# Moving two of four casting weight gathers behind the weight pairs in a mixture-of-experts loop

## The chip, the cores and the metric

The kernel runs on the 8 cores of one Trainium2 chip. Each core works on one of 8 batch entries (2048 tokens of 1024 values) with its own copy of every weight; the cores exchange nothing. The metric is the device time of the slowest core, in microseconds (us); less is better.

## The reference

Per batch entry, `xn = layernorm(x)`, and then

```
out = x + attention(xn) + moe(xn)
attention: 16 heads of 64, qkv = xn @ qkv_w.T + qkv_b, softmax(q k.T / 8) v, projection proj_w, proj_b
moe:  gate = xn @ gate_w + gate_b              (8 experts)
      top 2 experts of each token, softmax of the two gate values as weights
      expert e: gelu(xn @ w1[e] + b1[e]) @ w2[e] + b2[e]   (1024 -> 4096 -> 1024)
```

All inputs are float32. One expert's w1 and w2 are 8.4 million values, 33.6 MB in float32. The core holds one expert at a time.

## The kernel before

The kernel has three stages: layer norm, routing, attention and projection; then the experts; then a last pass that adds the two expert outputs of each token. The change is in the expert stage.

Routing sorts the 4096 (token, expert) pairs by expert into `NB` = 39 blocks of 128 rows, each of one expert, so a core goes through the 8 experts in order, some 3 to 6 blocks each, and changes expert 7 times. For a block the hidden dimension is cut into `NCK` = 16 chunks of 256. TensorE (`tensor_program`) goes through steps of one chunk: a wait for the chunk's weights, 16 matmuls with w1 (line 560, "F1"), then the 4 matmuls with w2 (line 574, "F2") of the chunk two steps earlier (`LAG` = 2). ScalarE does the gelu between them (line 676), and after the last chunk VectorE evicts the block (line 980) and SyncE stores it.

A chunk's weights are a [128, 4096] bf16 tile. They come in two ways, both issued by GpSimd (POOL) and both in the software DMA queue (q0 of the profile):

- Chunks 0 to 3 (`NALT` = 4) come by `fetch_cast` (line 1062): two indirect gathers a chunk, one of the w1 half and one of the w2 half, each 128 rows of 2048 values, read as float32 (8 KB a row) and written as bf16 (4 KB a row). Their tiles are doubled: `wck` for even blocks, `wodd` for odd ones. So they can be fetched a whole block ahead.
- Chunks 4 to 15 come as six pairs of chunks (`NPAIR` = 6) by `fetch_pair` (line 1067): one indirect gather of 128 rows of 16 KB, already bf16 (they were converted into DRAM during attention). Their tiles `wpair` stand once, so a pair can be fetched when the block before has done its F2 with it.

A gather whose weights are in the tile already moves nothing: its index is set out of bounds and the rows are dropped. For a pair that is so where block b has the expert of block b - 1 (`nidx`); for a casting gather, where block b has the expert of block b - 2, the last one in that tile (`nidx2`). So when block B is the first of a new expert, three sets move data: the casting gathers of block B, those of block B + 1, and the pairs of block B. All the others only count their semaphores up.

The order of issue is written out in `gpsimd_program`, lines 1093 to 1100. Iteration b issues, in this order, the casting gathers of block b + 1, chunk by chunk behind `f2_mm` of chunk 0, 1, 2, 3 of block b - 1, and then the pairs of block b, each behind the F2 of its second chunk of block b - 1. So iteration b runs while TensorE is in block b - 1. Before the loop, the prologue fetches block 0 and the casting gathers of block 1. TensorE waits for `s_w` or `s_wodd` before the F1 of chunks 0 to 3 (both halves must have landed) and for `s_wp` before the first chunk of each pair. The first block of a new expert is called B below.

Of the kernel before, what the change touches and what calls it, by code (L numbers as in the profile page):

```python
# [24 lines left out]
NB = 2 * S // BT + E - 1  # L25
# [3 lines left out]
NALT = 4  # L29
# [17 lines left out]
def build_program():  # L47
# [110 lines left out]
    def chunk(b, c):  # L158

        if c < NALT:  # L160
            return wodd[c] if b % 2 == 1 else wck[c]
        return wpair[(c - NALT) // 2][:, (c - NALT) % 2 * 4096:((c - NALT) % 2 + 1) * 4096]
# [830 lines left out]
    def gpsimd_program(e):  # L993
# [65 lines left out]
        def fetch_cast(b, c):  # L1059
            sem = s_wodd[c] if b % 2 == 1 else s_w[c]  # L1060
            for k in range(2):
                e.indirect_dma_start(chunk(b, c)[:, k * 2048:(k + 1) * 2048], None, d_we[c][k],  # L1062
                                     bass.IndirectOffsetOnAxis(ap=nidx2[:, b:b + 1], axis=0),
                                     bounds_check=last, oob_is_err=False).then_inc(sem, 16)

        def fetch_pair(b, p):
            e.indirect_dma_start(wpair[p][:, :], None, d_ws[p],  # L1067
                                 bass.IndirectOffsetOnAxis(ap=nidx[:, b:b + 1], axis=0),
                                 bounds_check=last, oob_is_err=False).then_inc(s_wp[p], 16)
# [21 lines left out]
        fetch_pair(0, NPAIR - 1)  # L1091

        for b in range(1, NB):
            for c in range(NALT):
                if b + 1 < NB:
                    e.wait_ge(sm["f2_mm"], NCK * (b - 1) + c + 1)
                    fetch_cast(b + 1, c)
            for p in range(NPAIR):
                e.wait_ge(sm["f2_mm"], NCK * (b - 1) + NALT + 2 * p + 2)
                fetch_pair(b, p)  # L1100
        for i in range(4):
            e.wait_ge(s_ys[i], 16 * ((NB - i + 3) // 4))
        for tt in range(NT):
# [7 lines left out]
    with nc.Block() as blk:  # L1111
        blk.sync(sync_program)
        blk.tensor(tensor_program)
        blk.scalar(scalar_program)
        blk.vector(vector_program)
        blk.gpsimd(gpsimd_program)
# [71 lines left out]
```

## Time and profile before

| what | value |
|---|---|
| median of 3 runs (lowest, highest) | 2667.22 us (2664.95, 2675.88) |
| profiled execution, first to last instruction of its slowest core (core 0) | 2676.8 us |
| the other 7 cores in it | 2545.7 to 2665.4 us |
| TensorE matmul, weight load | 2146.4 us (80%), 1326.1 us (50%) |
| ScalarE, VectorE, GpSimd | 1154.1, 862.8, 686.6 us |
| software DMA queue q0 | 286.08 MB, 62.1% of the 16 DMA engines' span |

The profile gives one span for the execution and no other time beside it; the span is 9.6 us above the median of the timed runs and 0.9 us above the highest of them.

How to read it: the page gives shares of the whole span. Asked of a stretch, the trace answers with the same views for that stretch. In the view of windows a row is: the stretch and its length in us; busy us and instructions of PE (matmul), PEld (weight load), DVE, ACT and POOL; the granted TensorE clock (1.00 is 2.4 GHz, 0.50 is 1.2 GHz); the mean share of the 16 DMA engines that was busy; and GB/s. In the timeline a row is: start and length in us, engine, line, operation, output<-input, count, and in brackets the idle time before it and what ended it. In the groups by line a row ends in busy us, mean ns of one, and the idle time of the engine before them with what ended it. Waits are: us in total, times, longest us. A GpSimd DMA instruction's length is the time to issue it; its data move later.

### The profile page before, as it was taken

Reading aid. Unit: us, or ns where it says so; the run is one execution under the profiler, and the core shown is the slowest. Engines: PE = TensorE matmul, PEld = TensorE weight load, DVE = VectorE, ACT = ScalarE, POOL = GpSimd, SP = SyncE. Lnnn points to the kernel's source line nnn. Section 1 sums busy time; section 2 is a strip of 40 time slices with the busy share of each in tenths; the row PEclk is TensorE's granted clock in tenths of the full one; section 3 lists DMA queues with packets and bytes.
Section 4 is the critical chain, followed back from the end, with each engine's and each line's share of the span. In section 5 each row is a group of like instructions: output and inputs, shape, how many; then the busy total and the mean of one; then the engine's idle time right before and its main releaser. Section 6 shows DMA issues by size and latency. Waiting matters only on the chain.

```text
span 2676.8 us, 55277 instructions; the slowest of 8 cores (2545.7 to 2676.8 us)
## 1 busy us (share of the span) xinstructions
PE 2146.4 (80%) x20538; PEld 1326.1 (50%) x20538; DVE 862.8 (32%) x985; ACT 1154.1 (43%) x2582; POOL 686.6 (26%) x695
## 2 busy tenths in 40 slices
PE   3888708888888899767989989989898888979960
PEld 2324304444444455423666666656566666656640
DVE  4278607777777698311000000000000000000015
ACT  4557607777777788700222323222232232323320
POOL 1200041001111010002443424434344343434323
PEclk9999858899888898888999989999999999999985
DMA  6999969999999999978493580957638383581029
GB/s 200 138 150 149 138 172 123 112 120 113 119 121 109 111 110 111 153 265 216 90 223 92 101 240 21 174 170 145 203 67 236 95 218 97 100 244 22 13 82 303
DMA packets 143518, 379.27 MB, mean 142 GB/s; under 512 B 61865, under 2 KB 62745, under 8 KB 137122
## 3 DMA queue, kind: packets, MB, share of 16 engines
q0 software_dynamic: 109952, 286.08, 62.1%
q1 hardware_dynamic: 28306, 79.43, 9.6%
q10 hardware_dynamic: 5008, 10.22, 1.3%
q8 instruction: 179, 2.93, 0.5%
q14 instruction: 73, 0.60, 0.1%
HBM read 1080.66 MB, written 146.28 MB: 458 GB/s over the span
## 4 chain that ended last, share of the span: by engine, by line
PE 69%; DMA 15%; issue 8%; ACT 5%; DVE 2%; SPq 0%; POOL 0%; ACTq 0%; DVEq 0%; POOLq 0%
PE pg L560 19%; PE pg L574 18%; PE pg L412 12%; DMA wpair<-ws,nidx 10%; PE pg L390 6%; PE pg L423 5%; PE pg L379 4%; ACT prob L652 2%; PE pg L344 2%; DMA xin<-x 2%; DMA xf<-x 2%; PE pg L523 1%; ACT k L621 1%; ACT q L621 1%; DVE mqparts L890 1%
## 5 line engine op out<-in xcount | busy, mean ns | idle before, releaser
L676 ACT ACTIVATE hb<-pg,b1k 128x128 bf16<-128x128 f32 x1248 | 385.4, 364 | 945.8 <-PE pg L560 754.1
L890 DVE TENSOR_REDUCE mqparts<-pg 128x2 f32<-128x1024 f32 x512 | 613.8, 1221 | 261.5 <-PE pg L392 256.9
L652 ACT ACTIVATE prob<-pg 128x512 bf16<-128x512 f32 x1024 | 581.7, 596 | 184.3 <-PE pg L423 93.1
L560 PE MATMUL pg<-xT,wpair 128*128 128x128 bf16 x7488 | 531.8, 224 | 141.5 <-DMA wpair<-ws,nidx 74.7
L560 PEld LDWEIGHTS pg<-xT,wpair 128*128 128x128 bf16 x7488 | 477.9, 101 | 279.5 <-issue 184.5
L412 PE MATMUL pg<-q,k 128*128 128x512 bf16 (+1 forms) x1024 | 425.7, 416 | 180.8 <-ACT prob L652 175.2
L574 PE MATMUL pg<-wpair,hb 128*128 128x512 bf16 x1872 | 500.9, 390 | 8.8 <-issue 8.2
L1067 POOL DMA_INDIRECT wpair<-ws,nidx x234 | 231.9, 991 | 756.0 <-PE pg L574 602.8
L423 PEld LDWEIGHTS pg<-v_sb,prob 128*128 128x128 bf16 x4096 | 250.8, 104 | 110.1 <-issue 47.0
L423 PE MATMUL pg<-v_sb,prob 128*128 128x65 bf16 x4096 | 284.3, 203 | 0.0
L412 PEld LDWEIGHTS pg<-q,k 128*128 128x128 bf16 (+1 forms) x1024 | 101.9, 100 | 342.6 <-issue 335.3
L980 DVE CAST yo<-pg 128x1024 bf16<-128x1024 f32 x39 | 47.8, 1225 | 673.3 <-PE pg L574 673.3
L574 PEld LDWEIGHTS pg<-wpair,hb 128*128 128x128 bf16 x1872 | 167.6, 100 | 131.8 <-issue 26.9
L971 DVE COPY xT<-pg 128x1024 bf16<-128x1024 bf16 x39 | 27.0, 692 | 603.8 <-PE pg L537 443.6
L390 PE MATMUL pg<-k,q 64*128 64x512 bf16 x512 | 211.1, 412 | 9.6 <-DVE mqparts L890 6.1
L392 PE MATMUL pg<-k,q 64*128 64x512 bf16 x512 | 211.6, 413 | 0.0
L1062 POOL DMA_INDIRECT wck<-w,nidx x160 | 158.3, 989 | 193.7 <-ACT prob L652 105.2
L1062 POOL DMA_INDIRECT wodd<-w,nidx x152 | 150.3, 989 | 184.6 <-PE pg L528 100.2
L379 PE MATMUL pg<-xnT,wqkbf 128*128 128x512 bf16 x512 | 187.9, 398 | 2.0 <-ACT q L621 1.1
L390 PEld LDWEIGHTS pg<-k,q 64*128 64x128 bf16 x512 | 47.8, 93 | 112.9 <-issue 96.8
L1006 POOL DMA_DIRECT2D ws<-wp x24 | 18.3, 801 | 288.2 <-ACT prob L652 156.5
L1054 POOL DMA_INDIRECT b1k<-b1r,widx x39 | 36.9, 946 | 208.1 <-ACT prob L652 206.9
(127 smaller groups left out, 1449.8 us busy)
## 6 DMA issues: line engine op xcount, KB each, us to landing
ws<-wp POOLq DMA_DIRECT2D x24, 4096.0 KB, 243.0
xd<-zero ACTq DMA_DIRECT2D x1, 9984.0 KB, 236.4
xl<-xd SPq DMA_DIRECT2D x39, 256.0 KB
ys<-yo SPq DMA_DIRECT2D x39, 256.0 KB
xring<-x SPq DMA_DIRECT2D x16, 512.0 KB, 6.4
stg<-wqk SPq DMA_DIRECT2D x16, 512.0 KB, 18.0
xin<-x SPq DMA_DIRECT2D x16, 512.0 KB, 5.3
x<-x1o SPq DMA_DIRECT2D x16, 512.0 KB, 3.1
```

What stands on the lines that cost most here:

```text
L379: ins = e.matmul(bank, wqkbf[q % 2][:, dt * 256 + which * 128:dt * 256 + which * 128 + 128], xnT_r[:, dt, n4 * 512:(n4 + 1) * 512], start= ...
L390: e.matmul(half(n % 2, 1), q0[q % 3][0:64, qt * 128:(qt + 1) * 128], k0[q % 3][0:64, kn * 512:(kn + 1) * 512], start=True, stop=True)
L392: e.matmul(half(n % 2, 0), q1[q % 3][64:128, qt * 128:(qt + 1) * 128], k1[q % 3][64:128, kn * 512:(kn + 1) * 512], start=True, stop=True). ...
L412: e.matmul(half(2, u % 2), kk[q % 3][0:rows, kt * 128:(kt + 1) * 128], qq[q % 3][0:rows, qc * QC:(qc + 1) * QC], start=True, stop=True).th ...
L423: ins = e.matmul(half(3, 0)[:, qt * 65:qt * 65 + 65], prob[u % NPR][:, qt * 128:(qt + 1) * 128], v_sb[:, vo:vo + 65], start=(kt == 0 and q ...
L560: ins = e.matmul(f1[s % NF1][:, f * BT:(f + 1) * BT], chunk(b, c)[:, f * 1024 + dt * 128:f * 1024 + (dt + 1) * 128], xT[b % 2][:, dt * 128 ...
L574: ins = e.matmul(half(2 + b % 2, hh), hb[(s - LAG) % NHB][:, f * BT:(f + 1) * BT], chunk(b, c)[:, w2 + hh * 512:w2 + hh * 512 + 512], star ...
L652: e.activation(prob[u % NPR][:, :], half(2, u % 2), AF.Exp, bias=0.0, scale=1.0 / 8.0).then_inc(sm["exp"])
L676: e.activation(hb[s % NHB][:, f * BT:(f + 1) * BT], f1[s % NF1][:, f * BT:(f + 1) * BT], AF.Gelu, bias=b1k[:, 2 * s + f:2 * s + f + 1], sc ...
L890: e.reduce_max(parts[:, :, qt, kn], pg[n % 2][:, :].rearrange("p (h c) -> p h c", h=2), AX.X).then_inc(sm["red"])
L1062: e.indirect_dma_start(chunk(b, c)[:, k * 2048:(k + 1) * 2048], None, d_we[c][k], bass.IndirectOffsetOnAxis(ap=nidx2[:, b:b + 1], axis=0), ...
L1067: e.indirect_dma_start(wpair[p][:, :], None, d_ws[p], bass.IndirectOffsetOnAxis(ap=nidx[:, b:b + 1], axis=0), bounds_check=last, oob_is_er ...
```

## The change

The loop over the casting gathers is cut in two. Chunks 0 and 1 of block b + 1 stay where they were; chunks 2 and 3 are issued at the end of iteration b, behind the six pairs. The two waits on `f2_mm` that stood before chunks 2 and 3 go, as the last pair's wait is for a later count. The prologue, the tiles, the indices and the other engines' programs are the same.

```diff
         for b in range(1, NB):
-            for c in range(NALT):
+            for c in range(NALT // 2):
                 if b + 1 < NB:
                     e.wait_ge(sm["f2_mm"], NCK * (b - 1) + c + 1)
                     fetch_cast(b + 1, c)
             for p in range(NPAIR):
                 e.wait_ge(sm["f2_mm"], NCK * (b - 1) + NALT + 2 * p + 2)
                 fetch_pair(b, p)
+            for c in range(NALT // 2, NALT):
+                if b + 1 < NB:
+                    fetch_cast(b + 1, c)
```

## Rows read from the trace of the kernel before

**Rows 1.** Spans and granted clock of the cores.
```profile
core 0: 2676.8 us, clock 0.909
core 1: 2665.4 us, clock 0.911
core 7: 2613.0 us, clock 0.913
```
**Rows 2.** The page's chain that ended last, by line, share of span.
```profile
PE pg L560 19%; PE pg L574 18%; PE pg L412 12%; DMA wpair<-ws,nidx 10%; PE pg L390 6%; PE pg L423 5%; PE pg L379 4%; ACT prob L652 2%; PE pg L344 2%; DMA xin<-x 2%; DMA xf<-x 2%; PE pg L523 1%; ACT k L621 1%; ACT q L621 1%; DVE mqparts L890 1%
```
**Rows 3.** Waits of PE, core 0, 1300 to 2460 us (all seven switches).
```profile
PE pg L560 <- DMA wpair<-ws,nidx: 72.5, 32, 4.5
```
**Rows 4.** Groups by line, shapes apart, 1245 to 2590 us: F1 of chunks 0-3.
```profile
L560 PE MATMUL pg<-xT,wck 128*128 128x128 bf16 x1280 | 86.6, 222 | 1.1 <-DVE xT L971 1.1
L560 PE MATMUL pg<-xT,wodd 128*128 128x128 bf16 x1216 | 80.3, 219 | 0.0
```
**Rows 5.** The chain in order of time at the first switch: start, us, what.
```profile
1381.61 34.72 DMA wpair<-ws,nidx
...
1416.57 1.05 PE pg L560 x16
...
1421.94 1.05 PE pg L560 x16
```
**Rows 6.** Timeline of POOL at the first switch, core 0.
```profile
1324.91 0.99 POOL L1062 DMA_INDIRECT wck<-w,nidx  x1 [0.78 <-PE pg L574]
...
1335.45 0.99 POOL L1062 DMA_INDIRECT wck<-w,nidx  x1 [0.30 <-issue]
...
1353.61 0.99 POOL L1067 DMA_INDIRECT wpair<-ws,nidx  x1 [2.52 <-PE pg L574]
1355.38 0.99 POOL L1062 DMA_INDIRECT wodd<-w,nidx  x1 [0.78 <-PE pg L574]
...
1365.24 0.99 POOL L1062 DMA_INDIRECT wodd<-w,nidx  x1 [0.30 <-issue]
...
1385.12 0.99 POOL L1067 DMA_INDIRECT wpair<-ws,nidx  x1 [2.53 <-PE pg L574]
```
**Rows 7.** Windows at the first switch, core 0.
```profile
1324.00:1350.00 26.00, 24.49 (x284) 17.98 (x283) 0.69 (x1) 7.95 (x26) 11.99 (x13) 1.00 0.94 184
1350.00:1356.50 6.50, 6.50 (x75) 4.62 (x73) 1.23 (x1) 2.50 (x8) 2.96 (x3) 1.00 0.22 61
1356.50:1383.00 26.50, 24.53 (x276) 17.52 (x274) 0.69 (x1) 8.06 (x26) 11.88 (x12) 1.00 1.01 163
1383.00:1422.00 39.00, 27.98 (x263) 19.42 (x261) 1.92 (x2) 8.12 (x26) 11.86 (x12) 0.87 0.98 339
```
**Rows 8.** Windows of block B + 1's eight gathers: core 0's first, its seven summed.
```profile
1357.10:1384.20 27.10, 25.13 (x276) 17.64 (x273) 0.69 (x1) 8.67 (x28) 11.45 (x12) 1.00 1.02 168
...
sum 179.70, PE 164.56 PEld 118.33 DVE 4.84 ACT 52.89 POOL 74.29; mean PE 23.51 PEld 16.90 DVE 0.69 ACT 7.56 POOL 10.61
```
**Rows 9.** Windows of block B's eight gathers, the seven of core 0 summed.
```profile
sum 162.50, PE 147.09 PEld 104.37 DVE 4.84 ACT 48.46 POOL 70.66; mean PE 21.01 PEld 14.91 DVE 0.69 ACT 6.92 POOL 10.09
```
**Rows 10.** Windows of block B + 1's gathers, core 1: the longest, seven summed.
```profile
1388.00:1417.50 29.50, 26.94 (x285) 19.08 (x282) 0.69 (x1) 8.65 (x28) 12.80 (x13) 0.94 1.02 177
...
sum 191.40, PE 176.30 PEld 124.87 DVE 6.48 ACT 58.25 POOL 79.31; mean PE 25.19 PEld 17.84 DVE 0.93 ACT 8.32 POOL 11.33
```
**Rows 11.** Timeline of PE behind the last pair, first switch: chunks 14, 3.
```profile
1421.94 1.05 PE L560 MATMUL pg<-xT,wpair 128*128 128x128 bf16 x16
...
1430.72 1.06 PE L560 MATMUL pg<-xT,wodd 128*128 128x128 bf16 x16
```
**Rows 12.** The same at the fourth switch.
```profile
1914.52 1.05 PE L560 MATMUL pg<-xT,wpair 128*128 128x128 bf16 x16 [2.48 <-issue]
...
1924.96 1.06 PE L560 MATMUL pg<-xT,wodd 128*128 128x128 bf16 x16
```
**Rows 13.** Windows behind the last pair of the fourth switch.
```profile
1914.00:1918.00 4.00, 3.48 (x33) 2.73 (x34) 0.00 (x0) 0.62 (x2) 0.00 (x0) 0.73 0.03 0
```
**Rows 14.** Windows of the six pairs, the seven switches of core 0 summed.
```profile
sum 278.40, PE 199.51 PEld 137.43 DVE 13.41 ACT 61.21 POOL 90.76; mean PE 28.50 PEld 19.63 DVE 1.92 ACT 8.74 POOL 12.97
```

## The prediction

> **What bounds the kernel now.** I read the spans of the cores first: core 0 ends last at 2676.8 us, core 1 11.4 us earlier, and the second die well before, so cores 0 and 1 make the time [rows 1]. Then the chain that ended last: behind the matmuls its largest item is a DMA, the pairs, at 10% [rows 2]. It can only be a bound at the switches of expert, so I asked for the waits of TensorE over the stretch that holds all seven: 72.5 us in 32 waits, every one of them for a pair [rows 3]. That is the ceiling of what any earlier pair can give. The groups by line say the other half: F1 of chunks 0 to 3 never waits for its casting gathers (idle 0.0 and 1.1 us, the latter for VectorE) [rows 4].
>
> The first switch (B = block 4) shows why the pairs are late. The chain holds 34.7 us of pair transfer, issued at 1381.6; the F1 of chunk 12 starts at 1416.57 and that of chunk 14, the last pair, at 1421.94 [rows 5]. GpSimd issues three things that move data [rows 6]: the eight gathers of block B (1324.9 to 1335.5), the eight of block B + 1 (1355.4 to 1365.2), and the six pairs, of which the last is out at 1385.1, 37 us before it is used. So the issue is not late; the transfers are. The windows show the DMA engines at 0.94 while block B's gathers move, at 0.22 in a pause of some 6 us, at 1.01 for block B + 1's gathers and at 0.98 for the pairs [rows 7]. The queue is served in order: the pairs' window opens where that of the gathers ahead of them closes. From 1356.5 to 1422 the queue alone sets the pace: eight gathers, then six pairs. TensorE needs two steps of 1.76 us for a pair and gets one each 278.4/42 = 6.6 us [rows 14].
>
> **The change, part by part.** The diff reads as if four gathers were taken from ahead of the pairs. But it is applied in every iteration, and one iteration's end is the next one's start. Follow B:
>
> - Iteration B - 1 (TensorE in block B - 2) moves chunks 2 and 3 of block B behind its own pairs, which are out of bounds and move nothing. These four gathers go from the middle of a 26 us transfer, where nothing waited for them, to the instant behind the last pair's issue, 1353.61 + 1.30 = 1354.9 on the first switch [rows 6].
> - Iteration B begins with chunks 0 and 1 of block B + 1: four gathers, which move data as before.
> - Then come the six pairs of block B, and behind them chunks 2 and 3 of block B + 1.
>
> So ahead of the pairs there are again eight gathers: four of block B where four of block B + 1 were. Nothing is taken out of the queue; what was in the pause before now stands in the critical run. The pause only grows on its other side, as block B's first four gathers end some 11 us earlier.
>
> *Gain.* The run of eight starts when its first gather is issued: 1354.9 instead of 1355.38, as it need not wait for the next F2. That is 0.47 us a switch, 7 x 0.47 = 3.3 us. Later gathers are issued every 1.3 us and move in 3.2 us, so neither the remaining waits nor the two that go are felt. The GpSimd time is the same, as the number of instructions is.
>
> *Cost.* Four gathers now stand behind the last pair, and they carry chunks 2 and 3 of the very next block. The F1 of chunk 14 starts as the last pair lands; chunk 3 of the next block is five steps later: 1430.72 - 1421.94 = 8.78 us at the first switch [rows 11], 1924.96 - 1914.52 = 10.44 us at the fourth [rows 12]. The longer one has the clock at 1.2 GHz for a part of it (a mean of 0.73 in that window) [rows 13]; on core 0, three switches are like the first and four like the fourth. The gathers need four times one gather's duration. Block B + 1's eight take 179.7/56 = 3.21 us each over core 0's seven switches [rows 8], block B's 162.5/56 = 2.90 us [rows 9]. Landing latency is the same at both ends, the last pair's and the gathers', and drops out. I take 3.2, since the tail runs straight behind the pairs and the other cores are at their own switches then, as they are in rows 8: 4 x 3.2 = 12.8 us. Chunk 2 needs half of it, 6.4 us, against 8.78 - 1.76 = 7.0: just in time. Chunk 3 is late by 12.8 - 8.8 = 4.0 us at three switches and by 12.8 - 10.4 = 2.4 us at four: 12.0 + 9.6 = 21.6 us. TensorE runs in order, with only F2 of two chunks behind the wait, so nothing catches up.
>
> *Sum.* 21.6 - 3.3 = 18.3 us: 2676.8 becomes 2695.1. Core 1 has longer gathers, 191.4/56 = 3.42 us [rows 10], and six of its seven switches are like the first: about 6 x 4.9 + 3.2 - 3.3 = 29 us, which brings it to 2694, just under core 0. Added to the median of 2667.2 instead of the profiled span: 2685.5 us.
>
> *Bounds.* The trace of before shows no gather behind a pair, so its price is bounded. Low: 2.9 us each gives 3 x 2.8 + 4 x 1.2 = 13.2, net 9.9 us; were the gathers so short that chunk 3 is in time (2.2 us), the net is the gain, -3.3 us. High: the longest set on either core, 29.5/8 = 3.69 us [rows 10], gives 3 x 6.0 + 4 x 4.3 = 35, net 32 us. A stall of TensorE behind the last pair may also cost clock: with the low clock the same stretch was 10.44 - 8.78 = 1.66 us longer, so at most 7 x 1.66 = 11.6 us more. I count none of it in the value, and part of it in the range.
>
> The Trainium skill weighs against this size: "DMA: Bandwidth & Descriptors", section "Anatomy of one DMA — SWDGE (gpsimd) path", fits a DMA as some 2.0 us fixed plus its bytes at 436 GB/s. For a gather that reads 1 MiB that is 2.4 us in a run of them, an estimate; four take 9.6 us, the stall is 0.8 us at three switches and none at four, and the sum would be 2666 us. The rows have 2.9 to 3.4 us for the same gathers, and by them the price stands.
>
> **The rivals.**
>
> *The tail is hidden (not slower).* The four gathers behind the last pair run alone, without block loads or other cores beside them, and land within the five steps. It decides at 8.8/4 = 2.2 us a gather; between that and 2.9 us the net is -3 to +10 us. The middle is some 2.6 us: 3 x 1.6 = 4.8, net +1.5, so 2669. For it: an uneven end of the pairs, where some DMA engines start on the gathers before the last pair has landed. Against it: no set in rows 8 to 10 has a mean near it. By the fit cited above this is the outcome.
>
> *The pairs land earlier (faster).* If the four moved gathers were truly gone from ahead of the pairs, each switch would win 4 x 3.2 = 12.8 us less the 4.0 us of the tail; 7 x 8.8 = 62, and the waits of 72.5 us allow it [rows 3]: 2605 us. It needs block B's chunks 2 and 3 to have moved before block B + 1's chunk 0 is issued. They are issued 1.3 us behind the last out-of-bounds pair and take 12.8 us, so they cannot, unless the queue serves them in another order than that of issue.
>
> *The tail costs clock too (slower still).* Each stall of 3 to 4 us is followed by a stretch at 1.2 GHz, here outside any pair wait that would hide it: 18.3 + 11.6 = 30, so 2697. For it: rows 13 is such a stretch behind a wait of 2.5 us. Against it: at the first switch there was none behind the last pair.
>
> **How the numbers follow.** Forecast 0.58 (2674 to 2695 by its own bounds), tail hidden 0.27, tail and clock 0.10, pairs earlier 0.05. 0.5%, about what a measurement of this kernel can tell from no change, is 13.3 us. Of the forecast some 0.04 lies under it, so slower 0.54 + 0.10 = 0.64, within 0.27 + 0.04 = 0.31, faster 0.05. Low end: 2667.2 plus 2 us, which leaves the lower half of the hidden tail and the earlier pairs out; high end: plus 36 us, between the high bound and the sum with all the clock.
>
> **What would show it.** In the changed kernel's trace: (1) DMA engines busy without a pause from some 1355 us at the first switch until 12 us past the last pair; (2) the waits for pairs still near 72 us on core 0 over its switches, and the pairs' windows as long as before; (3) new waits of TensorE's F1 on `wodd` and `wck`, 7 in number and 2 to 5 us each, none before; (4) the block behind each switch block longer by 2 to 5 us. Waits for pairs that fall by more than 10 us would prove the second rival; no waits on `wodd` and `wck`, the first. The prediction is wrong in its working if the pairs' start moves by more than 1 us a switch, and in its size if the tail's gathers take under 2.8 or over 3.6 us.

## The result and the profile after

The changed kernel takes 2798.38 us (median of 6 runs, 2784.98 to 2878.07) against 2671.55 us (2659.26 to 2684.25): the ratio is 1.0442, 95% interval 1.035 to 1.0534. The ratio and its interval are of the runs in which no die was over 1% longer than the other at a lower clock, which leaves two of the six after; the medians of all are 127 us apart. Slower was forecast, but by 18 us; it is some 120.

The spans of the cores after, where [rows 1] had core 0 as the slowest:

```profile
core 0: 2621.7 us, clock 0.916
core 7: 2792.0 us, clock 0.888
die 0 (median of its cores): 2609.5 us, clock 0.916
die 1 (median of its cores): 2755.2 us, clock 0.892
```

The slow cores are now on the other die, and die 0 is faster than it was. So I compare cores that stall with cores that stall, and cores that don't with cores that don't.

The chain that ended last, by line, after ([rows 2] before):

```profile
PE pg L560 20%; PE pg L574 19%; PE pg L412 12%; PE pg L390 6%; PE pg L423 5%; PE pg L379 4%; DMA wodd<-w,nidx 3%; ACT prob L652 2%; DMA wpair<-ws,nidx 2%; PE pg L344 2%; DMA xin<-x 2%; DMA xf<-x 2%; PE pg L523 1%; DMA wck<-w,nidx 1%; ACT k L621 1%
```

The pairs fell from 10% to 2% of it, the casting gathers came in with 3% and 1%, and yet the span grew. So look at the waits of TensorE on the slowest core, 7, after (1300 to 2460 us):

```profile
PE pg L560 <- issue: 128.4, 171, 1.8
...
PE pg L574 <- issue: 22.3, 36, 1.2
...
PE pg L560 <- DMA wpair<-ws,nidx: 13.5, 8, 2.3
```

"Issue" is idle time in which the engine waited for nothing that the profile shows. On the slowest core before, core 0, the same view had this beside the row of [rows 3]:

```profile
PE pg L560 <- issue: 54.5, 81, 2.5
```

It was there to be read, three quarters of the pairs' 72.5 us, and the prediction passed over it: it took the 32 waits for pairs for all of TensorE's waits. Most of it does not belong to the switches. The evictions of core 7 after (timeline of VectorE) give the length of a block without a switch, 37.5 us:

```profile
1824.85 1.23 DVE L980 CAST yo<-pg 128x1024 bf16<-128x1024 f32 x1 [16.05 <-PE pg L574]
1862.36 1.23 DVE L980 CAST yo<-pg 128x1024 bf16<-128x1024 f32 x1 [16.05 <-PE pg L574]
1899.83 1.23 DVE L980 CAST yo<-pg 128x1024 bf16<-128x1024 f32 x1 [16.05 <-PE pg L574]
```

and those of core 0 before, in its quickest blocks, 30.4 to 30.5 us (its median is 32.1):

```profile
1292.05 1.23 DVE L980 CAST yo<-pg 128x1024 bf16<-128x1024 f32 x1 [19.99 <-PE pg L574]
1322.48 1.23 DVE L980 CAST yo<-pg 128x1024 bf16<-128x1024 f32 x1 [14.47 <-PE pg L574]
1352.96 1.23 DVE L980 CAST yo<-pg 128x1024 bf16<-128x1024 f32 x1 [12.89 <-PE pg L574]
```

A core that does not stall takes 28.6 us, before and after. On the cores that stall, the medians are 30.7 to 32.1 us before and 35.1 to 37.5 us after: 2 to 3.5 us a block lost before, 6.5 to 9 us after.

Inside the first of these blocks of core 7 after, GpSimd (timeline) issues a pair and eight gathers, which move no weights, without one wait for TensorE in between:

```profile
1825.43 0.99 POOL L1067 DMA_INDIRECT wpair<-ws,nidx  x1 [2.52 <-PE pg L574]
1826.69 0.99 POOL L1062 DMA_INDIRECT wck<-w,nidx  x1 [0.27 <-issue]
1827.95 0.99 POOL L1062 DMA_INDIRECT wck<-w,nidx  x1 [0.27 <-issue]
...
1834.24 0.99 POOL L1062 DMA_INDIRECT wodd<-w,nidx  x1 [0.27 <-issue]
1835.50 0.99 POOL L1062 DMA_INDIRECT wodd<-w,nidx  x1 [0.27 <-issue]
```

and the windows of that stretch (columns as in the rows ahead of the prediction) show what TensorE does meanwhile:

```profile
1825.50:1830.50 5.00, 5.00 (x59) 3.59 (x57) 0.58 (x1) 1.25 (x4) 3.92 (x5) 1.00 0.37 105
1830.50:1838.50 8.00, 2.50 (x19) 1.20 (x16) 0.00 (x0) 0.63 (x2) 4.91 (x5) 0.88 0.06 2
1838.50:1842.50 4.00, 3.89 (x25) 2.78 (x25) 0.00 (x0) 1.26 (x4) 0.00 (x0) 0.50 0.00 0
```

59 matmuls in the first 5 us; then, some 5 us into GpSimd's run, 19 in 8 us, with holes of 0.5 to 1.8 us in the middle of a chain of matmuls, in which TensorE waits for nothing that the profile shows; then, the run over, 25 in 4 us at 1.2 GHz (granted clock 0.50). The stall costs twice, as idle time and then as clock. In the next block the last four gathers of the run do move weights, 2.1 MB, and it is 37.5 us long too: here the bytes make no difference.

In the kernel before, the same stall stops itself. Timeline of GpSimd, core 0 before:

```profile
1299.66 0.99 POOL L1062 DMA_INDIRECT wodd<-w,nidx  x1 [0.30 <-issue]
1300.95 0.99 POOL L1062 DMA_INDIRECT wodd<-w,nidx  x1 [0.30 <-issue]
1303.71 0.99 POOL L1062 DMA_INDIRECT wodd<-w,nidx  x1 [1.78 <-remote]
```

TensorE stops at 1301.0, so the F2 that the last chunk's gathers wait for is late; GpSimd pauses 1.78 us, and TensorE goes on from 1303. One of the two waits on `f2_mm` that the change takes away was that brake. On a core that does not stall the same waits hold nothing up: core 7 before issues nine DMAs in a row in 28 of its blocks, and loses no time by it.

Core 7 was not a stalling core in the profile of before, and shows the whole price. Windows of its expert stage before, then after:

```profile
1292.00:2522.00 1230.00, 1113.78 (x12413) 808.48 (x12410) 71.63 (x75) 380.97 (x1212) 505.45 (x511) 0.97 0.58 137
```
```profile
1292.00:2707.00 1415.00, 1214.42 (x12422) 849.39 (x12419) 72.12 (x75) 378.26 (x1212) 509.33 (x515) 0.91 0.48 119
```

185 us more: 101 of matmul busy time for the same matmuls (clock 0.97 to 0.91), and 84 of idle time. The idle time is the difference of two large things: over this stage 179 us of issue waits came, and the pairs' waits went from 116.2 to 13.5 us, since a slow TensorE hides the transfers.

### The profile page after: what moved, and what is told of

Same layout as the page of the kernel before. It is cut to its first block, busy times and chain, and to the rows that moved or that the text cites. A ratio compares the mean times of both kernels' runs of the same rounds, so it can differ in the third digit from the quotient of the medians.

```text
span 2792.0 us, 55203 instructions; the slowest of 8 cores (2597.2 to 2792.0 us)
## 1 busy us (share of the span) xinstructions
PE 2209.5 (79%) x20538; PEld 1350.0 (48%) x20538; DVE 863.5 (31%) x985; ACT 1157.7 (41%) x2582; POOL 688.9 (25%) x695
## 4 chain that ended last, share of the span: by engine, by line
PE 70%; issue 11%; DMA 11%; ACT 4%; DVE 2%; POOL 1%; SPq 0%; another core or an unknown queue 0%; ACTq 0%; DVEq 0%; POOLq 0%
PE pg L560 20%; PE pg L574 19%; PE pg L412 12%; PE pg L390 6%; PE pg L423 5%; PE pg L379 4%; DMA wodd<-w,nidx 3%; ACT prob L652 2%; DMA wpair<-ws,nidx 2%; PE pg L344 2%; DMA xin<-x 2%; DMA xf<-x 2%; PE pg L523 1%; DMA wck<-w,nidx 1%; ACT k L621 1%
## 5 line engine op out<-in xcount | busy, mean ns | idle before, releaser
L560 PE MATMUL pg<-xT,wpair 128*128 128x128 bf16 x7488 | 573.6, 230 | 172.9 <-issue 151.5
L560 PEld LDWEIGHTS pg<-xT,wpair 128*128 128x128 bf16 x7488 | 501.7, 103 | 328.4 <-issue 233.5
L574 PE MATMUL pg<-wpair,hb 128*128 128x512 bf16 x1872 | 523.1, 405 | 1.1 <-issue 0.9
L574 PEld LDWEIGHTS pg<-wpair,hb 128*128 128x128 bf16 x1872 | 175.4, 104 | 131.3 <-issue 34.7
L574 PE MATMUL pg<-wck,hb 128*128 128x512 bf16 x320 | 86.9, 385 | 13.8 <-issue 12.8
L574 PE MATMUL pg<-wodd,hb 128*128 128x512 bf16 x304 | 83.6, 385 | 14.2 <-issue 13.2
```

Of the source, the lines that this page charges most:

```text
L560: ins = e.matmul(f1[s % NF1][:, f * BT:(f + 1) * BT], chunk(b, c)[:, f * 1024 + dt * 128:f * 1024 + (dt + 1) * 128], xT[b % 2][:, dt * 128 ...
L574: ins = e.matmul(half(2 + b % 2, hh), hb[(s - LAG) % NHB][:, f * BT:(f + 1) * BT], chunk(b, c)[:, w2 + hh * 512:w2 + hh * 512 + 512], star ...
```

## The experiments

My theory after the result: eight gathers and a pair, issued without a wait for TensorE, keep TensorE from its instructions on the die that stalls (burst theory). The rivals were the new place of the gathers, at the block boundary; that any missing wait does harm; and that the stall belongs to the execution and not to the kernel. In the table the length of a block is the median distance of a core's evictions (38 distances) in the profiled execution; the four values of a die are given as a range. Each ratio is to the kernel before on the same chip (e1 to e4 on one, e5 to e7 and e8 to e10 on two others); for e2 and e4 it is that of the medians and has no interval.

| kernel | ratio to before (95%) | block, die 0 (us) | block, die 1 (us) |
|---|---|---|---|
| before | 1 | 30.7 to 32.1 | 28.6 |
| after | 1.044 (1.035 to 1.053) | 28.6 | 35.1 to 37.5 |
| e1 order of after, old pace | 0.999 (0.991 to 1.008) | 28.6 | 30.7 to 32.6 |
| e2 order of before, no pace | 1.054 | 28.6 | 36.5 to 37.3 |
| e3, e7, e10 one DMA a step | 0.974 (0.966 to 0.983), 0.975 (0.970 to 0.980), 0.981 (0.976 to 0.987) | 28.6 | 28.6 |
| e4 after again | 1.038 | 28.6 | 35.2 to 37.6 |
| e5 run of nine cut in two | 1.012 (1.002 to 1.021) | 28.6 | 31.0 to 33.1 |
| e6 gathers merged, a run of four or five | 0.992 (0.988 to 0.997) | 28.6 | 30.1 to 30.7 |
| e8 order of after, one DMA a step | 0.989 (0.983 to 0.996) | 28.6 | 28.6 |
| e9 split index, one DMA a step | 0.960 (0.955 to 0.966) | 28.6 to 29.2 | 28.6 to 29.5 |

**e1: the order alone.**

```diff
             for c in range(NALT // 2):
                 if b + 1 < NB:
-                    e.wait_ge(sm["f2_mm"], NCK * (b - 1) + c + 1)
+                    e.wait_ge(sm["f2_mm"], NCK * (b - 1) + c + (3 if b > 1 else 1))
                     fetch_cast(b + 1, c)
...
             for c in range(NALT // 2, NALT):
                 if b + 1 < NB:
+                    e.wait_ge(sm["f2_mm"], NCK * b + c - 1)
                     fetch_cast(b + 1, c)
```

> The changed kernel's order of issue (chunks 2 and 3 behind the pairs), with the pacing of the kernel before given back: one chunk's two gathers for each F2 step of TensorE, chunks 2 and 3 of block b+1 behind F2 of chunks 0 and 1 of block b, then chunks 0 and 1 of block b+2 behind F2 of chunks 2 and 3. Burst theory (the two removed waits were the pace; eight gathers and a pair issued without a wait starve TensorE of instructions on one die): blocks without a switch on the stalling die fall from 34.4 to 37.5 us back to 30.5 to 31.5 us, and only the tail of chunks 2 and 3 stays, 10 to 25 us over the kernel before, ratio 1.003 to 1.010. Place theory (gathers at the block boundary, beside the store and load of a block, do the harm wherever they are paced): blocks stay at 34 us and over, ratio 1.03 to 1.05.

Blocks are back at 30.7 to 32.6 us, where the kernel before has 30.7 to 32.1, and the ratio is 0.999. Waits of TensorE, core 7:

```profile
PE pg L560 <- DMA wpair<-ws,nidx: 91.4, 38, 3.8
PE pg L560 <- issue: 32.9, 56, 2.2
PE pg L574 <- issue: 18.5, 32, 1.1
PE pg L560 <- DMA wck<-w,nidx: 8.7, 3, 3.2
PE pg L560 <- DMA wodd<-w,nidx: 6.9, 3, 2.4
```

On core 7 issue waits fell from 151 to 51 us, with nothing changed but waits: two put back, two set two steps later. The new order by itself costs nothing that this comparison can tell: its interval holds the low end of the 10 to 25 us expected, not the high one.

**e2: the missing pace alone.**

```diff
             for c in range(NALT):
                 if b + 1 < NB:
-                    e.wait_ge(sm["f2_mm"], NCK * (b - 1) + c + 1)
+                    if c == 0:
+                        e.wait_ge(sm["f2_mm"], NCK * (b - 1) + NALT)
                     fetch_cast(b + 1, c)
```

> The order of the kernel before (all eight gathers ahead of the pairs), without the pace: one wait for F2 of chunk 3, then eight gathers in a row. Burst theory: blocks without a switch on the stalling die lengthen to 34 to 38 us though the order is the old one; with some 5 us more at each of the seven switches, as the gathers start four steps later, the ratio is 1.03 to 1.06. Place theory: blocks stay at 30.5 to 31.5 us as in the kernel before, only the later start costs, about 35 us, ratio 1.01.

The blocks take 36.5 to 37.3 us with the old order, away from the block boundary: the place theory falls. Core 7:

```profile
PE pg L560 <- issue: 106.7, 149, 1.7
PE pg L560 <- DMA wpair<-ws,nidx: 58.6, 25, 4.6
PE pg L574 <- issue: 24.5, 38, 1.5
```

**e3, e7, e10: one DMA a step.** An entry (v, i) of the list issues, behind F2 number v of block b - 1, gather i of block b + 1, or from i = 8 on pair i - 8 of block b.

```diff
+        SPREAD = ((1, 0), (2, 1), (3, 2), (4, 3), (5, 4), (6, 8), (7, 5), (8, 9), (9, 6), (10, 10),
+                  (11, 7), (12, 11), (14, 12), (16, 13))
         for b in range(1, NB):
...
+            for v, i in SPREAD:
...
+                e.wait_ge(sm["f2_mm"], NCK * (b - 1) + v)
...
```

> All 14 weight DMAs of a block issued one for each F2 step (gathers behind F2 of chunks 0, 1, 2, 3, 4, 6, 8 and 10, pairs behind chunks 5, 7, 9, 11, 13 and 15), so GpSimd never issues two without a wait for TensorE between them. Burst theory: blocks without a switch are 28.6 to 29.5 us on both dies, the slowest core gains 50 to 80 us, ratio 0.97 to 0.98. Place theory: the gathers beside the boundary and the number of DMAs are the old ones, blocks stay near 31 us, ratio 0.995 to 1.005.

> The kernel with one weight DMA for each F2 step once more, with five rounds for an interval. Burst theory: blocks without a switch of 28.6 us on every core, ratio 0.965 to 0.985. Rival, that the stall comes and goes with the execution and not with the kernel: blocks of 30.5 us or more on one die, ratio 0.99 to 1.01.

> The kernel of e3 beside e8 and e9 on their chip: ratio 0.970 to 0.980, blocks without a switch of 28.6 us, no F1 waits for wck and wodd, waits for pairs of 80 to 115 us a core.

All eight cores take 28.6 us, in all three profiles, with the same 14 DMAs a block. Core 7 of e3:

```profile
PE pg L560 <- DMA wpair<-ws,nidx: 103.0, 33, 5.2
PE pg L560 <- issue: 1.5, 1, 1.5
PE pg L574 <- issue: 0.4, 1, 0.4
```

Issue waits are all but gone (under 8 us on every core of the three profiles), the pairs' waits stand as on a core that never stalled. So the kernel decides whether cores stall: with this one, none did in three profiled executions on three chips. The three ratios lie between 0.974 and 0.981; e10's is just above the 0.970 to 0.980 expected.

**e4: after again.**

> The changed kernel once more, beside the others on one chip. Both theories: ratio 1.035 to 1.05, blocks without a switch of 34 to 38 us on the die that stalls and 28.6 us on a die that does not, F1 waits for the casting gathers of 10 to 25 us on each core.

Blocks and ratio as expected. Core 0, which does not stall, has 106.5 us of waits for pairs and 10.6 us for the casting gathers, the low edge of what was expected for them; core 5 has none of the latter.

**e5 and e6: how long a run may be.**

```diff
-                    e.wait_ge(sm["f2_mm"], NCK * (b - 1) + c + 1)
+                    e.wait_ge(sm["f2_mm"], NCK * (b - 1) + 5)
```

> The changed kernel with one pause given back: chunks 2 and 3 stay straight behind the last pair, but chunks 0 and 1 of the next iteration wait for F2 of chunk 4, so a run of nine DMAs without a wait (a pair and eight gathers) becomes two of five. Burst theory, with harm that begins some 5 to 6 us into a run as in the traces so far: a run of five takes 6.5 us, so blocks without a switch on the stalling die fall from 34 to 38 us to 28.6 to 31 us; with the tail of chunks 2 and 3 the ratio is 0.98 to 1.00. Rival, that any gathers issued without a wait of their own do the harm, however few: blocks stay at 33 us and over, ratio 1.02 to 1.05.

```diff
-            for k in range(2):
-                e.indirect_dma_start(chunk(b, c)[:, k * 2048:(k + 1) * 2048], None, d_we[c][k],
+            e.indirect_dma_start(chunk(b, c)[:, :], None, d_we[c],
...
```

> The changed kernel, each chunk's two casting gathers made one of 128 rows of 4096 values (the same bytes, half the DMAs; weights laid out side by side in DRAM), the order and the missing waits as in the change. If the harm goes with the number of DMAs in a run, a run of nine becomes one of five, some 6.5 us, and blocks without a switch on the stalling die fall to 28.6 to 31 us, ratio 0.98 to 1.00. Rival, that the place or the missing waits do it whatever the number: blocks stay at 33 us and over, ratio 1.02 to 1.05.

Two runs of five give 31.0 to 33.1 us, more than the 28.6 to 31 expected, and a ratio of 1.012 instead of 0.98 to 1.00. With the same bytes in half the gathers, a block of e6 has one run of four or five (the wait that is left before chunk 1 can hold the last gather back), and takes 30.1 to 30.7 us, ratio 0.992. Issue waits of core 7, e5 and then e6:

```profile
PE pg L560 <- issue: 61.4, 96, 1.2
...
PE pg L574 <- issue: 12.3, 24, 1.0
```
```profile
PE pg L559 <- issue: 18.8, 30, 1.4
PE pg L573 <- issue: 7.7, 17, 1.0
```

So the harm goes with the length of the runs: 28.6 us a block at one DMA a step, 30.1 to 30.7 with one run of four or five, 31.0 to 33.1 with two runs of five, 35.1 to 37.5 with a run of nine. A run of five is not yet free; that any missing wait costs the full price is refuted. The "5 to 6 us into a run" that I had read off two traces is not a limit.

**e8: the order's own price, without stalls.** As e3, but chunks 2 and 3 of block b + 1 are issued behind F2 1 to 4 of block b.

```diff
-                if i < 2 * NALT:
-                    fetch_half(b + 1, i // 2, i % 2)
+                if i < 4:
+                    fetch_half(b, 2 + i // 2, i % 2)
+                elif i < 8:
+                    fetch_half(b + 1, (i - 4) // 2, i % 2)
```

> The changed kernel's order (chunks 2 and 3 of block b+1 behind the pairs of block b), but one weight DMA for each F2 step as in e3, so that no core stalls between instructions and the order's own price is left. The prediction's sum: over the kernel of e3 some 16 to 20 us, of which F1 waits for wck and wodd are 10 to 22 us on each core; waits for pairs within 10 us of those of e3; ratio to the kernel before 0.980 to 0.985. Rival, the tail is hidden: no F1 waits for wck and wodd, ratio as e3, 0.973 to 0.976.

Waits of TensorE on core 0, e8 and then e10, which ran beside it:

```profile
PE pg L560 <- DMA wpair<-ws,nidx: 110.6, 31, 6.9
PE pg L560 <- DMA wodd<-w,nidx: 11.5, 4, 3.7
PE pg L560 <- DMA wck<-w,nidx: 6.3, 2, 3.2
```
```profile
PE pg L560 <- DMA wpair<-ws,nidx: 104.2, 33, 7.4
```

The tail is there, 17.8 us of waits that e10 lacks; over the eight cores it is 5.2 to 20.1 us, on four of them under the 10 to 22 expected. The waits for pairs of core 5 are 41 us under those of e10, more than the 10 us allowed for, and I have no cause for it; on the others they differ by 11 us at most. The ratio, 0.989, is above the 0.980 to 0.985 expected and 0.008 above that of e10, some 21 us, but the two intervals overlap; the mean span of the eight cores is 10 us longer. I take the price as 10 to 20 us and not closer.

**e9: what the change reads as.** Chunks 2 and 3 are fetched early with the index `nidx`, which moves data only for the first block of an expert, and late with a new one, `nidx3`, which moves data only for its second block. The chunks' gathers are merged as in e6, so a block has 12 weight DMAs, one a step.

```diff
+                if v in (1, 2):
+                    fetch_part(b + 1, v - 1, nidx2)
+                elif v in (3, 5):
+                    fetch_part(b + 1, 2 + (v - 3) // 2, nidx)
+                elif v in (4, 7):
+                    fetch_part(b, 2 + (v - 4) // 3, nidx3)
+                else:
+                    fetch_pair(b, (v - 6) // 2)
```

> What the change reads as, made true: chunks 2 and 3 are fetched early (beside chunks 0 and 1, with an index that moves data only for the first block of an expert) and late (in the block itself, with an index that moves data only for the second block), so at a switch only chunks 0 and 1 of block B+1 stand ahead of the pairs. Chunks come with one merged gather each; 12 weight DMAs a block, one for each F2 step at most. Prediction's queue: the pairs start four gathers, some 12.8 us, earlier at each of the seven switches; waits for pairs fall from about 100 us a core to 20 to 40 us, F1 waits of 10 to 25 us for wck and wodd come, the net is 40 to 65 us under e3, ratio 0.950 to 0.962. Rival, pairs bound by their own transfer and not by what stands ahead: waits for pairs stay over 80 us, ratio 0.97 to 0.98.

0.960, the best of all, 0.021 under e10 and within what was expected. Core 7, whose pairs' waits were 116.2 us before and 110.6 us in e10:

```profile
PE pg L559 <- DMA wpair<-ws,nidx: 44.1, 21, 3.8
PE pg L559 <- DMA wck<-w,nidx: 12.5, 8, 3.1
PE pg L559 <- DMA wodd<-w,nidx: 11.1, 5, 2.7
```

With the four gathers really gone from ahead of the pairs, 55 to 75 us of waiting for pairs go on each core and 17 to 30 us of tail come (10 to 25 expected). The waits for pairs end at 17.2 to 49.4 us, where 20 to 40 were expected. The merging, the second difference from e10, does not do it: on cores 0 to 3 of e6, which have it without stalls, the waits for pairs are 92.0 to 106.6 us.

## Why the prediction was wrong

- **The queue (right).** The change does not take gathers from ahead of the pairs. At each switch of core 0, 1024 rows of 4 KB, which are eight gathers, move straight ahead of the pairs before and after alike, and after it 512 more straight behind them. Its waits for pairs where it does not stall are 104.2 to 109.2 us with the old order (e3, e7, e10) and 102.8 us in after; the other runs with the new order have 80.5 (e1) to 110.6 (e8). The 72.5 us of the profile before, forecast to stay, were that low because core 0 stalled in it. e9, where the gathers are taken away, shows the gain that was argued for under the second rival: the change did not reach it.
- **The tail (there, and right in size on one core only).** Core 0 after, which runs without stalls:

```profile
PE pg L560 <- DMA wpair<-ws,nidx: 102.8, 41, 8.7
PE pg L560 <- DMA wodd<-w,nidx: 11.8, 4, 3.7
PE pg L560 <- DMA wck<-w,nidx: 7.8, 3, 3.7
```

  Seven waits, one at each switch, 19.6 us, where the working had 21.6. On cores 1 to 3 it is 9.3 to 12.5 us; for core 1, which the working took to be worse off, it had 32.6 and the trace 9.3. The four gathers behind the last pair are why. Windows from the end of the last pair's rows to the end of theirs, core 0 and core 1 after:

```profile
1409.90:1422.30 12.40, 8.94 (x100) 6.36 (x100) 1.23 (x1) 3.13 (x10) 3.10 (x4) 1.00 1.01 157
```
```profile
1914.80:1924.60 9.80, 8.94 (x100) 6.35 (x100) 1.23 (x1) 3.13 (x10) 2.96 (x3) 1.00 0.99 186
```

  On core 0 a gather takes 2.8 to 3.2 us there, near the 3.2 of the working; on core 1 it takes 2.46 us at five of the seven switches, which is inside the 2.2 to 2.9 us of the rival that hides the tail. The fit that the Trainium skill gives ("DMA: Bandwidth & Descriptors", section "Anatomy of one DMA — SWDGE (gpsimd) path") makes it 2.4 us a gather, an estimate. The trace agrees with it at those five switches, and not on core 0.
- **The removed waits (the step that failed).** "Later gathers are issued every 1.3 us and move in 3.2 us, so neither the remaining waits nor the two that go are felt." That looked only at whether the gathers need them. It did not ask what TensorE does while GpSimd issues without a pause, nor why GpSimd paused 1.78 us at one of these waits on core 0. The term was put at 0; it is some 5 us a block on top of the 3 that were there, in the 31 blocks without a switch, less what the slower TensorE saves in waits for pairs: e1 takes it away and e2 brings it back alone. Slower was right as a direction, but by luck in the main: the tail that was forecast is 10 to 20 us of some 120.
- **What the profile of before had shown.** The issue waits of 54.5 us, and blocks of 30.7 to 32.1 us on one die and 28.6 us on the other, in the same program. The prediction explained neither, and priced only what happens at the seven switches, while the edit acts in every pass of the loop. No rival named it, so the range had no room for it. (A smaller slip: the net bounds of 9.9 and 32 us give 2677 to 2699 us, not the 2674 to 2695 beside the forecast's chance.)
- **The clock.** A cost in clock was foreseen, but behind the tail, at 1.66 us a switch. It came with the issue stalls in the main, and the longer busy time is over half of core 7's 185 us.

What stays open: why TensorE has no instruction to run while GpSimd issues such a run. The Trainium skill ("Runtime: NRT & Kernel Launch", section "Instruction fetch mechanics") says that the sequencer streams its own instructions in blocks of 16 KiB and that the cost of crossing from one block to the next is mostly hidden. No run here shows whether that stream is what is late, so "kept from its instructions" is a name for the issue waits and not a finding. The holes do not go with the packets of the instruction queue: in the view of the DMA queues for core 7 after, none moves from 1868 to 1876 us, in the middle of one stall, and one does from 1831 to 1838 us, in that of the block before. What picks the die is open too. It is die 0 in the profile of before and die 1 in every other profile with stalls, and cores 4 to 7 took over 2690 us in all twelve executions of the changed kernel (after and e4), so it does not seem to change with the execution.

## What to carry to other kernels

A wait that no data needs can still be the pace of the engine that issues; before one is removed or moved, look at what the other engines do while the issuer runs free, and at "issue" in their waits. Follow a reordered loop over its own seam: what goes behind the end of one iteration stands ahead of the start of the next. And a DMA that moves nothing is not free: spread such DMAs over the steps of the engine that they feed, one to a step, which was worth 2 to 3% here, and 4% with the gathers split by need.

## What was not expected of the hardware

- Eight gathers that drop all their rows, 1.26 us apart on GpSimd's queue, held TensorE to 19 matmuls in 8 us where 59 had taken 5 us, and did so only on the cores of one die; on the other, the same program, issuing nine and ten in a row, ran its blocks in 28.6 us to a tenth.
- The stall came with the DMA engines busy for 0.06 of the time and with 2.1 MB of weights to move alike, and went away with 14 DMAs a block of the same kind spread out (e3); so it goes with how closely they are issued, not with the bytes. A gather that drops all its rows still puts packets in the queue: 2016 of 4 bytes in the block from 1824.9 us, 144 for each of its 14 DMAs.
- The granted clock was 0.50 for the 4 us behind such a stall, and 0.91 instead of 0.97 over the expert stage of core 7.
